# Layer norms ahead of attention and FFN: the apply step moved from VectorE to ScalarE

## The chip, the cores and the metric

One core of one Trainium2 chip. The metric is the device time of one execution in microseconds (us). Engines: PE is TensorE (PEld its weight loads), DVE is VectorE, ACT is ScalarE, POOL is GpSimd, SP is SyncE, which issues most DMAs.

## What is computed

Two decoder layers over a batch of 8 sequences of 256 tokens with 256 features, 16 heads of 16. The first layer norms ahead of each part, the second behind it and has a mixture of experts:

```python
# layer 0
h = layernorm(x, ln1_g, ln1_b); x = x + attn(h, h, causal=True)
h = layernorm(x, ln2_g, ln2_b); x = x + attn(h, x_en, causal=False)
h = layernorm(x, ln3_g, ln3_b); x = x + relu(h @ w1 + b1) @ w2 + b2
# layer 1
x = layernorm(x + attn(x, x, causal=True), ln1)
x = layernorm(x + attn(x, encoder_output, causal=False), ln2)
x = layernorm(x + moe(x), ln3)          # 8 experts, top 2
```

## The kernel before

The kernel has an attention part, up to about 890 us of the trace, and an expert part behind it. The change lies in the attention part alone.

**Calls.** An attention call is one stage (0 to 3: the four attentions of the two layers) of one lane (0 to 7: the eight sequences). The calls run in the order stage 0 of lanes 0 to 7, stage 1 of lanes 0 to 7, and so on (`ORDER`). Stages 0 and 2 are causal. Stage 1 takes its keys and values from the context `cT`, which is loaded, so only its queries need the norm. The FFN of a lane follows its stage 1.

**One call.** Its steps are: `ln` and `apply` (the norm), `T` (TensorE transposes the normed rows `h` into PSUM, ScalarE copies them to `hT` and applies the norm's gain and shift there), `q`, `k`, `v` (projections, L648 and L675; ScalarE and VectorE split Q and K into three bfloat16 parts, with GpSimd), `max` for each of 16 heads (TensorE forms scores, L698 and L702, VectorE takes their row maxima, L998 to L1001), `shift` (TensorE transposes the maxima, L709; ScalarE and VectorE copy them, L884 and L1008), `head` for each head (TensorE forms the scores again with the maxima taken off, L727, ScalarE takes the exp, L929), `mask` for each head of a causal call (GpSimd zeroes the upper triangle of `probs`, L585), `weigh` in two halves of 8 heads (TensorE multiplies `probs` by the values, L746; ScalarE copies the result to `u`, L901), then `turn`, `out_T`, `wo` and the addition to `x`. `weigh` of the first half waits for the mask of head 7, the last of its eight.

**Order.** Each engine runs its steps in an order fixed ahead of time. `plan_call` gives every step a time in units of which a call has 16 (`SLOT`), taken from the table `AT`; `run` (L369) adds a lag for each engine and kind of step (`LAG`) and sorts. So several calls interleave on every engine: while call n has its heads, call n+1 has its maxima and the norm for call n+3 or so is made. An engine that waits for a semaphore holds up all steps behind it. Nothing in the plan is measured when it runs.

**The norm.** Step `ln` on VectorE (`norm`, L945) takes two bn_stats and two bn_aggr, one for each half of the rows, into `mean_var`. Step `ln` on GpSimd (`inverse_root`, L518) waits for them, adds eps and raises to the power -0.5 into `rstd`. Step `apply` on VectorE (`apply_norm`, L963, planned at `ln` + 3.6) waits for `rstd` and writes `h` with two tensor_scalar: subtract the mean, multiply by the root (L974). The FFN has its own target `h_ffn` and its own small buffers. TensorE's `rows_T` (L633) waits in `wait_norm` (L382) for whichever step ended the norm.

The post-norms of stage 3 and the final ones have another form, in three steps (`by_three`): GpSimd also computes `offset` = -mean * root (two more small operations, L529 and L531), ScalarE's step `scale` (L844, planned at `ln` + 2.4) applies root and offset in place on `x` by two activations (L848), and GpSimd's step `gain` multiplies by the gain and adds the shift. `norm_before` (L376) finds the norm that last used the same small buffers, so that they are not overwritten early.

By these numbers the plan puts, in a norm of stage 0 (lane 5 taken): on VectorE `ln` behind the 13th of the 16 maxima of call n+1 and `apply` behind the last; on GpSimd `ln` between the masks of heads 6 and 7 of call n; on TensorE the products of the first half, the transposed maxima, heads 11 and 12, and then the transposes of `h`. Step `bias` of GpSimd (L568) adds a bias to `x`.

Of the kernel before, what the change touches and what calls it, by code (L numbers as in the profile page):

```python
# [13 lines left out]
ACT = mybir.ActivationFunctionType  # L14
# [33 lines left out]
FFN, FINAL = "ffn", "final"  # L48
# [8 lines left out]
PRE, POST = (0, 1, FFN), (3, FINAL)  # L57
# [27 lines left out]
def place_calls():  # L85

    return {call: n for n, call in enumerate(ORDER)}, {call: m for m, call in enumerate(call for call in ORDER if not CAUSAL[call[0]])}


CALL, CONTEXT = place_calls()  # L90


def by_three(lane, stage):

    return stage in POST and lane < B - 1


def plan_norm(at, lane, stage):
    return [(at, kind, lane, stage) for kind in (("ln", "scale", "gain") if by_three(lane, stage) else ("ln", "apply"))]


def plan_call(n):

    c, lane = ORDER[n]
    steps = [(AT[kind], kind, lane, c) for kind in ("T", "q", "k", "v", "bias", "shift", "turn", "out_T", "wo")]
    if c != 2:
        steps += plan_norm(AT["post_ln" if c in POST else "ln"], lane, c)
    if not CAUSAL[c] and CONTEXT[c, lane] + CONTEXTS < 2 * B:
        steps += [(AT["context"], "context", lane, c)]
    for kind in ("max", "head", "mask") if CAUSAL[c] else ("max", "head"):  # L110
        pass_of = "max" if kind == "max" else "head"
        steps += [(AT[pass_of] + PACE[pass_of] * h, kind, lane, (c, h)) for h in range(H)]
    for half in range(2):
        steps += [(AT[f"weigh{half}"], kind, lane, (c, half)) for kind in ("weigh", "out")]
    if c == 1:
        later = FFN_LATER[lane]
        steps += plan_norm(AT["ffn_ln"] + later, lane, FFN) + [(AT["ffn_T"] + later, "T", lane, FFN), (AT["ffn_bias"] + later, "bias", lane, FFN)]
        steps += [(at + later, kind, lane, j) for kind in ("up", "down") for j, at in enumerate(AT[kind])]
    elif c == CALLS - 1:
        steps += plan_norm(AT["final_ln"], lane, FINAL) + [(AT["store"], "store", lane, FINAL)]  # L120
        later = AT["later"] * (B - 1 - lane)
        steps += [(AT[kind] + later, kind, lane, FINAL) for kind in ("final_T", "router", "pick", "rank", "place", "scatter")]
        steps += [(at + later, "share", lane, i) for i, at in enumerate(AT["shares"])]
        if lane in (B - 3, B - 2):
            steps += [(AT["fill"] + later, "fill", lane, FINAL)]
    if n == 1:
        steps = [(SECOND["ln" if kind == "apply" else kind] - SLOT if kind in SECOND or kind == "apply" else at, kind, lane, arg) for at, kind, lane, arg in steps]
    return [(n * SLOT + at, kind, lane, arg) for at, kind, lane, arg in steps]
# [65 lines left out]
def attention_part(nc, t, x_rows, slots_x, ident, minus_half, eps, w1, w2, b1_expert, tile_expert, tile_source):  # L194
    with ExitStack() as ctx:
        def sb(name, shape, dt=F32):
            return ctx.enter_context(nc.sbuf_tensor(name, shape, dt))

        def ring(n, name, shape, dt=F32):
            return [sb(f"{name}{i}", shape, dt) for i in range(n)]  # L200
# [4 lines left out]
        def sem(name):  # L205
            return ctx.enter_context(nc.semaphore(name))
# [6 lines left out]
        at = 0  # L213
# [10 lines left out]
        def of_row(i):  # L224
            return row[:, i * D:(i + 1) * D]
# [3 lines left out]
        gain = {k: of_row(CALLS + 1 + i) for i, k in enumerate(POST)}  # L229
# [6 lines left out]
        x = [r[:, :, 0:D] for r in x_row]  # L236
# [6 lines left out]
        h = ring(2, "h", [P, TILES, D])  # L243
        hT = ring(2, "hT", [P, KC, S])
        h_of = {FFN: sb("h_ffn", [P, TILES, D])}
# [42 lines left out]
        stats, mean_var, var_eps, rstd, offset = ({k: sb(f"{name}_{k}", [P, TILES] + more) for k in uses} for name, more in (("stats", [6]), ("mean_var", [2]), ("var_eps", []), ("rstd", []), ("offset", [])))  # L288

        def use(stage):  # L290
            return stage if stage in uses else "main"
# [20 lines left out]
        scaled = sem("scaled")  # L312
# [38 lines left out]
        def nth(kind, lane, arg):  # L351

            return PLACE[kind, lane, arg] + 1
# [22 lines left out]
        def norm_before(lane, stage):  # L376

            same = [(other, s) for _, kind, other, s in STEPS if kind == "ln" and use(s) == use(stage)]
            at = same.index((lane, stage))
            return same[at - 1] if at and by_three(*same[at - 1]) else None  # L380

        def wait_norm(engine, lane, stage):  # L382
            if by_three(lane, stage):
                engine.wait_ge(gained, nth("gain", lane, stage))
            else:
                engine.wait_ge(h_ready, nth("apply", lane, stage))

# [9 lines left out]
        def _(sp):  # L397
# [83 lines left out]
            def store(lane, _):  # L481

                wait_norm(sp, lane, FINAL)
                sp.dma_start(x_rows[0:P * ALL_TILES, :].rearrange("(p m) d -> p m d", p=P)[:, lane * TILES:(lane + 1) * TILES, :], x[lane]).then_inc(stored, 16)
# [23 lines left out]
        def _(pool):  # L508
# [9 lines left out]
            def inverse_root(lane, stage):  # L518
                k = use(stage)
                pool.wait_ge(var_ready, nth("ln", lane, stage))  # L520
                other = norm_before(lane, stage)
                if other:
                    pool.wait_ge(scaled, nth("scale", *other))
                pool.tensor_tensor(var_eps[k][:], mean_var[k][:, :, 1], eps[:], ALU.add)
                pool.drain()
                if by_three(lane, stage):
                    pool.tensor_tensor(rstd[k][:], var_eps[k][:], minus_half[:], ALU.pow)
                    pool.drain()
                    pool.tensor_tensor(offset[k][:], mean_var[k][:, :, 0], rstd[k][:], ALU.mult)  # L529
                    pool.drain()  # L530
                    pool.tensor_tensor(offset[k][:], none[:], offset[k][:], ALU.subtract).then_inc(rstd_ready, 1)  # L531
                else:
                    pool.tensor_tensor(rstd[k][:], var_eps[k][:], minus_half[:], ALU.pow).then_inc(rstd_ready, 1)
# [53 lines left out]
            def scatter(lane, stage):  # L587
# [6 lines left out]
                for i in range(TILES):  # L594
                    for j in range(TOP):
                        pool.indirect_dma_start(slots_x, bass.IndirectOffsetOnAxis(ap=slot_of[:, j, lane * TILES + i:lane * TILES + i + 1], axis=0), x_row[lane][:, i, :], None).then_inc(scattered, 16)

            inverse_root(0, 0)
            pool.wait_ge(h_ready, 1)
            other_constants()  # L600
# [4 lines left out]
        def _(pe):  # L605
# [27 lines left out]
            def rows_T(lane, stage):  # L633
                if stage == 2:

                    pe.wait_ge(x_ready, nth("down", lane, TILES - 1))
                    src = x[lane]
                else:
                    wait_norm(pe, lane, stage)
                    src = x[lane] if stage in POST else h_of[stage] if stage == FFN else h[CALL[stage, lane] % 2]  # L640
                transpose_rows(take("T", lane, stage), src).then_inc(work_full, 1)
# [132 lines left out]
            def final_T(lane, stage):  # L774
                idle_at_end(lane, WARM_FINAL_T)
                wait_norm(pe, lane, stage)
                transpose_rows(take("final_T", lane, stage), x[lane]).then_inc(work_full, 1)
# [50 lines left out]
        def _(act):  # L828
# [15 lines left out]
            def scale(lane, stage):  # L844
                k = use(stage)
                act.wait_ge(rstd_ready, nth("ln", lane, stage))
                for i in range(TILES):
                    last = act.activation(x[lane][:, i, :], x[lane][:, i, :], ACT.Identity, scale=rstd[k][:, i:i + 1], bias=offset[k][:, i:i + 1])  # L848
                last.then_inc(scaled, 1)

            def final_T(lane, stage):
# [91 lines left out]
        def _(dve):  # L943

            def norm(lane, stage):  # L945

                if stage == 0:
                    dve.wait_ge(x_in[lane], 16)
                if stage == FFN:
                    wait_past(dve, work_full, filled("T", lane - 1, FFN) if lane else 0)  # L950
                k = use(stage)
                other = norm_before(lane, stage)
                if other:
                    dve.wait_ge(rstd_ready, nth("ln", *other))
                for i in range(TILES):
                    dve.bn_stats(stats[k][:, i, :], x[lane][:, i, :])
                dve.drain()
                for i in range(TILES):
                    dve.bn_aggr(mean_var[k][:, i, :], stats[k][:, i, :])
                dve.drain()  # L960
                dve.sem_inc(var_ready, 1)
# [661 lines left out]
```

## Time and profile before

| | us |
|---|---|
| median of 3 runs | 1222.42 |
| lowest and highest | 1221.4, 1225.18 |
| the profiled execution | 1223.96 |
| span of its trace | 1222.2 |

Rows of the trace give times from the start of the span. A row of the timeline has the start, the length, the engine, the line, the operation, out<-in, and in brackets the idle time ahead of it and what ended it. Rows with an x and a number merge neighbouring instructions of one line, and the length is that from the first's start to the last's end. Idle time of an engine that nobody waits for costs nothing.

### The profile page before, as it was taken

Reading aid. Unit: us, or ns where it says so; the run is one execution under the profiler, and the core shown is the slowest. Engines: PE = TensorE matmul, PEld = TensorE weight load, DVE = VectorE, ACT = ScalarE, POOL = GpSimd, SP = SyncE. Lnnn points to the kernel's source line nnn. Section 1 sums busy time; section 2 is a strip of 40 time slices with the busy share of each in tenths; the row PEclk is TensorE's granted clock in tenths of the full one; section 3 lists DMA queues with packets and bytes.
Section 4 is the critical chain, followed back from the end, with each engine's and each line's share of the span. In section 5 each row is a group of like instructions: output and inputs, shape, how many; then the busy total and the mean of one; then the engine's idle time right before and its main releaser. Section 6 shows DMA issues by size and latency. Waiting matters only on the chain. (4 is left out here: it accounts for less than half of the span.)

```text
span 1222.2 us, 26984 instructions
## 1 busy us (share of the span) xinstructions
PE 1092.2 (89%) x8941; PEld 900.1 (74%) x8941; DVE 823.1 (67%) x2495; ACT 729.8 (60%) x1537; POOL 513.1 (42%) x732
## 2 busy tenths in 40 slices
PE   7688889999999999998999988887879999999960
PEld 7366667768887787876777766655669999999960
DVE  2677878775655555546777777764358888888856
ACT  4355565665555455445566666544339888988942
POOL 4355555331222213334667256442242444544544
PEclk9699999999999999999999999987889999999985
DMA  7774848554344434434756645540566878887764
GB/s 176 154 118 75 118 82 108 93 84 59 43 62 65 66 53 54 71 51 56 152 86 93 92 71 92 88 84 28 201 227 204 241 231 231 248 236 232 234 185 146
DMA packets 110313, 152.35 MB, mean 125 GB/s; under 512 B 23040, under 2 KB 94976, under 8 KB 103424
## 3 DMA queue, kind: packets, MB, share of 16 engines
q1 hardware_dynamic: 99984, 138.64, 51.9%
q0 software_dynamic: 8352, 10.80, 4.5%
q10 hardware_dynamic: 1872, 1.60, 1.0%
q8 instruction: 56, 0.92, 0.4%
q14 instruction: 49, 0.40, 0.2%
HBM read 78.39 MB, written 21.62 MB: 82 GB/s over the span
## 5 line engine op out<-in xcount | busy, mean ns | idle before, releaser
L929 ACT ACTIVATE probs<-s 128x384 f32<-128x384 f32 (+1 forms) x512 | 263.7, 542 | 187.5 <-PE s L727 173.4
L1001 DVE TENSOR_REDUCE neg_max<-s 128x2 f32<-128x512 f32 x256 | 169.2, 689 | 94.8 <-PE s L702 89.8
L727 PE MATMUL s<-q_stack,k_stack 98*128 98x256 bf16 (+1 forms) x1024 | 177.1, 263 | 17.4 <-ACT probs L929 16.3
L585 POOL TENSOR_SCALAR_AFFINE_SELECT probs<-probs 128x256 f32<-128x256 f32 x256 | 101.1, 407 | 174.0 <-ACT probs L929 174.0
L998 DVE CUSTOM_DVE_ANT_0 s<-s,mask_qk 128x256 f32<-128x256 f32 x256 | 114.0, 445 | 83.8 <-PE s L699 77.8
L727 PEld LDWEIGHTS s<-q_stack,k_stack 98*128 98x128 bf16 x1024 | 90.8, 99 | 42.9 <-ACT probs L929 27.3
L746 PE MATMUL pv<-probs,v 128*32 128x256 f32 (+1 forms) x2048 | 115.2, 367 | 2.0 <-POOL probs L585 1.8
L1363 PE MATMUL moe<-rows_hi,e_w_hi 128*128 128x256 f32 x368 | 104.1, 283 | 4.1 <-DVE rows_lo L1474 4.1
L702 PE MATMUL s<-k_stack,q_stack 96*128 96x256 bf16 x512 | 98.2, 276 | 10.0 <-DVE neg_max L1001 8.3
L1363 PE MATMUL moe<-e_w_hi,e_hidden_hi 128*128 128x256 f32 x368 | 104.8, 285 | 0.0
L1363 PE MATMUL moe<-rows_hi,e_w_lo 128*128 128x256 f32 x368 | 103.6, 281 | 0.0
L1363 PE MATMUL moe<-rows_lo,e_w_hi 128*128 128x256 f32 x368 | 103.5, 281 | 0.0
L1363 PE MATMUL moe<-e_w_lo,e_hidden_hi 128*128 128x256 f32 x368 | 103.0, 280 | 0.0
L1363 PE MATMUL moe<-e_w_hi,e_hidden_lo 128*128 128x256 f32 x368 | 102.9, 280 | 0.0
L1478 DVE TENSOR_TENSOR e_hidden_lo<-e_hidden,e_hidden_hi 128x512 fp32r<-128x512 f32 x92 | 77.5, 843 | 35.7 <-ACT e_hidden_hi L1438 34.3
L648 PE MATMUL work<-hT,w_qk 128*128 128x256 f32 x384 | 93.8, 389 | 7.6 <-ACTq L841 6.9
L746 PEld LDWEIGHTS pv<-probs,v 128*32 128x32 f32 x2048 | 62.2, 112 | 43.1 <-issue 18.9
L698 PE MATMUL s<-k_stack,q_stack 96*128 96x256 bf16 x256 | 72.3, 283 | 23.4 <-DVE neg_max L999 16.4
L1311 POOL DMA_INDIRECT x_rows<-result,token x46 | 81.8, 1779 | 25.2 <-issue 24.9
L999 DVE CUSTOM_DVE_ANT_0 s<-s,mask_qk 128x128 f32<-128x128 f32 x256 | 84.7, 331 | 0.0
L648 PEld LDWEIGHTS work<-hT,w_qk 128*128 128x128 f32 x384 | 70.9, 193 | 18.6 <-ACTq L841 7.5
L1435 ACT ACTIVATE e_hidden<-moe,e_b 128x256 f32<-128x256 f32 x184 | 75.8, 462 | 11.2 <-PE moe L1363 11.1
(195 smaller groups left out, 2638.5 us busy)
## 6 DMA issues: line engine op xcount, KB each, us to landing
w<-in_expert_w SPq DMA_DIRECT2D x26, 1024.0 KB, 5.1
k_stack<-k_part SPq DMA_DIRECT2D x192, 128.0 KB, 4.1
e_w<-in_expert_w SPq DMA_DIRECT2D x24, 1024.0 KB, 5.4
q_stack<-q_part SPq DMA_DIRECT2D x180, 128.0 KB, 5.9
rows<-slots_x SPq DMA_DIRECT2D x25, 256.0 KB, 2.7
slots_x<-filler SPq DMA_DIRECT2D x8, 518.0 KB, 4.2
cT<-in_context SPq DMA_DIRECT2D x16, 256.0 KB, 5.3
e_b<-in_expert_b SPq DMA_DIRECT2D x24, 128.0 KB
```

Of the source, the lines that this page charges most:

```text
L585: pool.affine_select(out=blocks, in_=blocks, compare_op=ALU.is_ge, fill=0.0, base=0, pattern=[[0, TILES], [1, P]], channel_multiplier=-1). ...
L648: last = pe.matmul(dst[:, half * S:(half + 1) * S], w[:, k, half * P:(half + 1) * P], src[:, k, :], start=(k == 0), stop=(k == KC - 1))
L702: last = pe.matmul(dst[:, qt * S:(qt + 1) * S], q[:, qt * P:(qt + 1) * P], k, start=True, stop=True)
L727: last = pe.matmul(dst[:, kt * S:kt * S + S - q0], k[:, kt * P:(kt + 1) * P], q[:, q0:S], start=True, stop=True)
L746: last = pe.matmul(pv[32 * j:32 * j + 32, g * S + q0:(g + 1) * S], v[n % 3][:, kt, hd, :], probs[hd][:, kt * S:kt * S + S - q0], start=(kt ...
L929: act.activation(probs[hd][:, 0:width], s2[hd % 2][:, 0:width], ACT.Exp, scale=SCALE).then_inc(probs_ready, 1)
L998: dve.tensor_tensor_reduce(src[:, 0:S], src[:, 0:S], mask_qk[:].rearrange("p b s -> p (b s)"), -1.0, -MASKED, ALU.add, ALU.min, neg_max[:, ...
L999: dve.tensor_tensor_reduce(src[:, S:S + P], src[:, S:S + P], mask_qk[:, 1, :], -1.0, -MASKED, ALU.add, ALU.min, neg_max[:, 0, hd:hd + 1]). ...
L1001: dve.tensor_reduce(neg_max[:, :, hd], src[:].rearrange("p (t s) -> p t s", t=TILES), AX_X, ALU.max, negate=True).then_inc(s1_free, 1)
L1311: pool.indirect_dma_start(x_rows, bass.IndirectOffsetOnAxis(ap=token[i][:, m:m + 1], axis=0), result[i][:, m, :], None, compute_op=ALU.add ...
L1363: last = pe.matmul(dst, lhs[a], rhs[b], start=first and m == 0, stop=end and m == 2)
L1478: dve.tensor_tensor(hidden_lo[i][:, 2 * q:2 * q + 2, :], hidden[:, 2 * q:2 * q + 2, :], hidden_hi[i][:, 2 * q:2 * q + 2, :].bitcast(F32), ...
```

## The change

A second predicate, `by_act`, takes in `by_three` and also the norms ahead of the calls of the first layer (stage 0 for lanes 2 to 7, stage 1 for all lanes) and ahead of the FFN. Such a norm that is not `by_three` has the steps `ln` and `scale`, and no `apply`: GpSimd computes root and offset, ScalarE writes `h` (or `h_ffn`) from `x` by two activations with the root as scale and the offset as bias. TensorE waits for `scaled` instead of `h_ready`. VectorE keeps the moments. The two first norms of the kernel (lanes 0 and 1 of stage 0) stay as they are. The planned times are not changed: `scale` lies 2.4 units behind `ln`, where `apply` lay 3.6 behind it on VectorE's queue. On ScalarE's queue it comes between the exps of heads 9 and 10 in stages 0 and 1, and in the FFN of lanes 1 to 7 between the first copy of `u` and the last `hidden` activations of the lane before.

```diff
+def by_act(lane, stage):
+    return by_three(lane, stage) or stage in PRE and (stage != 0 or lane > 1)
 def plan_norm(at, lane, stage):
-    return [... for kind in (("ln", "scale", "gain") if by_three(lane, stage) else ("ln", "apply"))]
+    return [... for kind in (("ln", "scale", "gain") if by_three(lane, stage) else ("ln", "scale") if by_act(lane, stage) else ("ln", "apply"))]
 # norm_before
-            return same[at - 1] if at and by_three(*same[at - 1]) else None
+            return same[at - 1] if at and by_act(*same[at - 1]) else None
 # wait_norm
+            elif by_act(lane, stage):
+                engine.wait_ge(scaled, nth("scale", lane, stage))
 # inverse_root of GpSimd: root, then offset = -(mean * root)
-                if by_three(lane, stage):
+                if by_act(lane, stage):
                     pool.tensor_tensor(rstd[k][:], var_eps[k][:], minus_half[:], ALU.pow)
                     pool.drain()
                     pool.tensor_tensor(offset[k][:], mean_var[k][:, :, 0], rstd[k][:], ALU.mult)
                     pool.drain()
                     pool.tensor_tensor(offset[k][:], none[:], offset[k][:], ALU.subtract).then_inc(rstd_ready, 1)
 # scale of ScalarE
-                    last = act.activation(x[lane][:, i, :], x[lane][:, i, :], ACT.Identity, scale=rstd[k][:, i:i + 1], bias=offset[k][:, i:i + 1])
+                    dst = x[lane] if stage in POST else h_of[stage] if stage == FFN else h[CALL[stage, lane] % 2]
+                    last = act.activation(dst[:, i, :], x[lane][:, i, :], ACT.Identity, scale=rstd[k][:, i:i + 1], bias=offset[k][:, i:i + 1])
```

## Rows read from the trace of the kernel before

**Rows 1.** The page's first part: busy us, share of span, instructions of each engine.
```profile
PE 1092.2 (89%) x8941; PEld 900.1 (74%) x8941; DVE 823.1 (67%) x2495; ACT 729.8 (60%) x1537; POOL 513.1 (42%) x732
```

**Rows 2.** Busy time by stretch: us, then each engine, clock, DMA share, GB/s.
```profile
110.00:215.00 105.00, 95.21 (x896) 72.59 (x897) 82.00 (x358) 61.05 (x140) 57.99 (x116) 1.00 0.64 95
...
320.00:420.00 100.00, 100.00 (x720) 80.56 (x719) 55.05 (x109) 53.34 (x112) 21.05 (x26) 1.00 0.41 59
```

**Rows 3.** TensorE's waits, 110 to 215 us: us in total, times, longest.
```profile
PE s L698 <- DVE neg_max L999: 2.7, 8, 0.3
PE work L648 <- ACTq L841: 2.4, 3, 0.8
...
PE work L630 <- DVE h L974: 1.1, 5, 0.2
```

**Rows 4.** Timeline of GpSimd at the norm of lane 6, stage 0.
```profile
130.09 0.71 POOL L533 TENSOR_TENSOR rstd_main<-var_eps_main,minus_half 128x2 f32<-128x2 f32 x1
130.77 1.13 POOL L585 TENSOR_SCALAR_AFFINE_SELECT probs<-probs 128x256 f32<-128x256 f32 x3
```

**Rows 5.** Timeline of TensorE in the same stretch.
```profile
131.33 1.51 PE L746 MATMUL pv<-probs,v 128*32 128x256 f32 x32
132.98 0.39 PE L709 MATMUL work<-ident,neg_max 128*16 128x128 f32 x2
...
133.93 0.66 PE L630 MATMUL work<-ident,h 128*128 128x128 f32 x4 [0.23 <-DVE h L974]
...
135.73 1.99 PE L648 MATMUL work<-hT,w_qk 128*128 128x256 f32 x8 [0.81 <-ACTq L841]
```

**Rows 6.** Timeline of ScalarE in the same stretch.
```profile
131.44 0.49 ACT L929 ACTIVATE probs<-s 128x384 f32<-128x384 f32 x1 [0.30 <-PE s L727]
133.40 0.37 ACT L884 ACTIVATE neg_max_T<-work 16x256 bf16<-16x256 f32 x1 [1.48 <-PE work L709]
...
134.62 1.02 ACT L837 ACTIVATE hT<-work,columns 128x256 f32<-128x256 f32 x2
```

**Rows 7.** Line L974, the apply: duration in ns, min/median/max.
```profile
L974 DVE TENSOR_SCALAR h<-x,mean_var_main,rstd_main x32: 399/411/1254, 6.2 to 357.6; 128x256 f32<-128x256 f32 x32
L974 DVE TENSOR_SCALAR h_ffn<-x,mean_var_ffn,rstd_ffn x16: 401/878/1272, 260.9 to 496.1; 128x256 f32<-128x256 f32 x16
```

**Rows 8.** Timeline of GpSimd at a norm of stage 3, with offset.
```profile
601.35 0.71 POOL L527 TENSOR_TENSOR rstd_main<-var_eps_main,minus_half 128x2 f32<-128x2 f32 x1
...
602.54 0.19 POOL L531 TENSOR_TENSOR offset_main<-none,offset_main 128x2 f32<-128x2 f32 x1
```

**Rows 9.** Timeline of ScalarE at the same norm.
```profile
605.53 1.10 ACT L848 ACTIVATE x<-x,offset_main,rstd_main 128x256 f32<-128x256 f32 x2
```

**Rows 10.** Timeline of TensorE at the norm of lane 3, stage 0.
```profile
67.43 1.51 PE L746 MATMUL pv<-probs,v 128*32 128x256 f32 x32 [0.22 <-POOL probs L585]
68.86 0.39 PE L709 MATMUL work<-ident,neg_max 128*16 128x128 f32 x2
```

**Rows 11.** Timeline of ScalarE at the FFN's norm of lane 4.
```profile
393.66 0.57 ACT L901 ACTIVATE u<-pv 128x512 f32<-128x512 f32 x1
394.85 0.84 ACT L916 ACTIVATE hidden<-work,columns 128x256 f32<-128x256 f32 x2 [0.62 <-PE work L812]
395.87 0.66 ACT L839 ACTIVATE hT<-work 128x256 f32<-128x256 f32 x2 [0.18 <-issue]
```

**Rows 12.** Timeline of TensorE in the same stretch.
```profile
395.53 0.60 PE L630 MATMUL work<-ident,h_ffn 128*128 128x128 f32 x4
...
396.19 3.62 PE L819 MATMUL work<-w,hidden 128*128 128x256 f32 x16
```

**Rows 13.** Timeline of TensorE at the FFN's norm of lane 0.
```profile
260.60 0.66 PE L630 MATMUL work<-ident,h 128*128 128x128 f32 x4 [0.81 <-DVE h L974]
...
262.51 0.66 PE L630 MATMUL work<-ident,h_ffn 128*128 128x128 f32 x4 [1.03 <-DVE h_ffn L974]
```

**Rows 14.** Timeline of GpSimd in the same stretch.
```profile
260.14 0.70 POOL L533 TENSOR_TENSOR rstd_ffn<-var_eps_ffn,minus_half 128x2 f32<-128x2 f32 x1
```

More of the change, by code:

```diff
@@ L95, in by_three @@
     return stage in POST and lane < B - 1
+def by_act(lane, stage):
+    return by_three(lane, stage) or stage in PRE and (stage != 0 or lane > 1)
 def plan_norm(at, lane, stage):
-    return [(at, kind, lane, stage) for kind in (("ln", "scale", "gain") if by_three(lane, stage) else ("ln", "apply"))]
+    return [(at, kind, lane, stage) for kind in (("ln", "scale", "gain") if by_three(lane, stage) else ("ln", "scale") if by_act(lane, stage) else ("ln", "apply"))]
 def plan_call(n):
```

## The prediction

> **What bounds the kernel now.** I read the page first, then the busy times by stage, then who waits for whom, then single calls in order of time. TensorE is busy 89% of the span, VectorE 67%, ScalarE 60% [rows 1]. The change touches only the part before 500 us: calls of stages 0 and 1 and the FFN. In steady stage 0 (110 to 215 us) TensorE stands idle 9.8 of 105 us, VectorE is busy 82.0; from 320 to 420 us (stage 1 with the FFN, then the first calls of stage 2) TensorE has no idle left, VectorE is busy 55.1 and ScalarE 53.3 of 100 [rows 2]. So a microsecond freed on VectorE is worth something only where TensorE waits for that very microsecond. TensorE's waits for `h` in 110 to 215 us are 1.1 us in five calls, 0.22 each; it waits 0.8 in each stage 0 call for ScalarE's `hT`, and 0.3 at a time for VectorE's maxima [rows 3].
>
> One steady call shows the order (norm of lane 6, stage 0). GpSimd takes the inverse root from 130.09 to 130.80 and then three masks in a row from 130.77 [rows 4]; the first of these is head 7 of the call whose heads are being weighed, it ends near 131.15, and TensorE's products with the values, which wait for that mask, start at 131.33 [rows 5]. Then come the transposes of the maxima at 132.98, the transposes of `h` at 133.93 after 0.23 of waiting, and the projection of K at 135.73 after 0.81 of waiting [rows 5]. ScalarE meanwhile does the exp of head 10 at 131.44, then idles 1.48 us until the maxima are transposed, and starts `hT` at 134.62 without a gap [rows 6]. This shape repeats in eight norms: lanes 3 to 7 of stage 0 and lanes 0 to 2 of stage 1.
>
> **The change, part by part.** It moves 22 norms (6 of stage 0, 8 of stage 1, 8 of the FFN).
>
> *VectorE loses* two tensor_scalar per norm: 28 at a median of 411 ns and 16 at 878 ns [rows 7], 11.5 + 14.0 = 25.5 us, and with them its wait for the root. Nearly all of it is beside the path: in the steady call the next thing of VectorE (rest of the maxima) waits for ScalarE's copy of 133.40 [rows 6], which ends at 133.77, about when the apply ended (`h` is taken up at 133.93 [rows 5]). What is on the path is TensorE's wait for `h`: 0.22 per call in the eight calls.
>
> *ScalarE gains* two activations per norm. Not shown with `h` as their target; the same activation in place on `x` in stage 3 takes 1.10 us a pair [rows 9], 24.2 us in all. Only the target differs, so I bound it by 0.84 (the pair of `hidden`, as wide [rows 11]) and by 1.36, as far on the other side, and take 1.10, the row that does the same arithmetic. It stands ahead of the exp of head 10. Here first the rows: an activation is slower than the tensor_scalar beside it, 0.55 against 0.41 us [rows 7, 9], though not than the one into `h_ffn`. The Trainium skill (ScalarE: Activation LUTs, section Rules for kernel authors) says so as a rule, to put add and multiply on VectorE and not on ScalarE; by that rule the change loses, and the rival that carries it is the second below. In the steady call the cover holds: the offset is ready at 131.47 (next part), the pair ends at 132.6, head 10 near 133.1, and ScalarE's next work waits until 133.40 [rows 6]. TensorE's next use of head 10's bank comes after the transposes of the maxima. So the pair costs nothing here; without that cover it would cost 1.1.
>
> *GpSimd gains* two small operations and two drains per norm, mean times root and its negative. Stage 3's norms show them: the root ends at 602.06, the second operation at 602.73 [rows 8], so 0.67 us each, 14.7 in all. Behind them on GpSimd's queue stands, in the eight calls, the mask of head 7, for which TensorE's products with the values wait. TensorE has no spare time there: it starts 0.15 to 0.2 us after the mask in the steady call [rows 4, 5], and in lane 3 it already waits 0.22 for it [rows 10]. So these products start 0.65 us later (0.67 less the small overlap with which the next mask starts). From there I follow the call. The gap of 0.14 between the end of the products (132.84) and the transposes of the maxima [rows 5] is taken up, and the two then overlap by some 0.08 as in lane 3, where 67.43 + 1.51 lies past 68.86 [rows 10]: 0.65 - 0.14 - 0.08 = 0.43 is left. ScalarE's copy, exp, copy and `hT` hang on these transposes, one behind the other without a gap [rows 6], so `hT` and the projection of K come 0.43 later too; that the transposes of `h` no longer wait gives nothing back, because `hT` was not waiting for them. In lane 3, with no gap to take up, it is 0.65. In stage 1 the keys come from the context, K's projection does not wait for `hT`, and the 0.22 of waiting for `h` is given back: 0.43 - 0.22 = 0.21. Nothing later in the call refunds it, since VectorE, ScalarE and GpSimd are all fed by TensorE again after K's projection. Sum: 4 x 0.43 + 0.65 + 3 x 0.21 = 3.0 us.
>
> *The FFN* (lanes 1 to 7). The pair follows the copy of `u`, which ends at 394.23, and so runs to 395.3 or 395.25 with overlap; the last `hidden` activations start 0.4 to 0.5 later than their 394.85 [rows 11]. They used to end at 395.69, and their reader on TensorE starts at 396.19 [rows 12]: 0.50 less the drain of about 0.15 (seen as the 0.18 ahead of `hT` [rows 11]) leaves 0.35. So it just fits or costs 0.1; I take 0 and keep 0.48 as the other end. The transposes of `h_ffn`, at 395.53 [rows 12], come 0.2 after the pair. In lane 0 TensorE waits 0.81 for `h` of stage 1 and 1.03 for `h_ffn` [rows 13]. The first wait goes, but the second grows by as much: the root ends at 260.84 [rows 14], plus 0.67 plus 1.10 is 262.6, against 262.51: a cost of 0.14 with the semaphore's way.
>
> *The other new waits*: ScalarE for the offset (behind it head 10 and the copy of the maxima, costed above), VectorE's moments for GpSimd's last norm and GpSimd's root for ScalarE's last pair, both done a call earlier: nothing. Lane 2 of stage 0 ends in a wait for a DMA and gains nothing.
>
> **Sum.** 3.0 + 0.14 = 3.1 us later. The profiled execution took 1223.96 us (span 1222.2), 1.5 above the median of 1222.42; added to its own time that is 1227.1, and on the median 1225.5.
>
> **Rivals.**
> 1. *Faster: VectorE was what TensorE waited for.* If the masks are not held up, only the removed waits count: 8 x 0.22 and 0.81 + 1.03 in lane 0, 3.6 us: 1218.8. For it speaks that VectorE is busy 78% of stage 0 [rows 2]; against it, that GpSimd's order puts the root directly ahead of head 7's mask, and that the 0.81 of waiting for `hT` stays [rows 5]. The Trainium skill (Perfetto Trace Analysis, section Optimizing Scalar/DVE Operations) would move work to ScalarE if VectorE is saturated; the 55.1 of 100 above [rows 2] says it is not where most of these norms lie.
> 2. *Slower: ScalarE becomes late in the FFN.* If the 0.35 us of slack is not there, seven FFNs pay 0.48 each (3.4 us), and if the gap of 0.14 doesn't help, the eight calls pay up to 0.65 (5.2). It decides from the point at which the last `hidden` comes after TensorE's second set of transposes. 3.1 + 3.4 = 6.5: 1228.9; with both, 8.7: 1231.1.
> 3. *No change: GpSimd's 0.65 is swallowed* by waits for VectorE's maxima later in each call (0.3 at a time [rows 3]): 1222.4. Against it: VectorE itself waits for TensorE in the same stretch, so it is shifted along.
>
> **How the numbers follow.** Forecast 1225.5 (1223.5 to 1227.5): 0.47. Slower rival 0.25, no change 0.17, faster rival 0.11. Range: the bounds of forecast, the third and most of the second, 1220.5 to 1230.5. About 0.3%, 3.7 us, is what a measurement of this kernel can tell from no change; the forecast lies just inside. A third of the forecast's case and nearly all of the second rival lie above: slower 0.36. Half of the first rival lies below: faster 0.05. Same 0.59.
>
> **What would show it.** Right: products with the values 0.65 us later behind the root in the eight calls, with a wait for the mask ahead of them; no wait of TensorE for VectorE's `h`; calls of stage 0 some 0.4 us longer; from 300 us on the same pace as before. Wrong: products starting as soon as before (rival 1 or 3), or TensorE waiting for `hidden` (rival 2); a granted clock that rises at another time early in the span would overrule all of this.

## The result and the profile after

The changed kernel takes 1226.75 us (median of 20 runs, 1222.44 to 1231.06) beside 1224.22 us of the kernel before (20 runs): ratio 1.0025, 95% interval 1.0015 to 1.0035, which is 1.8 to 4.3 us slower. The forecast was 3.1 us slower; its 1225.5 us stood on the first three runs of the kernel before (1222.42), so the differences are to be compared and not the times. In a second comparison the ratio was 1.0024 (1.001 to 1.0038). Ratios here and below leave out slow runs (2179.87 us in the first experiment, 1239.54 and 1591.05 of the kernel before beside it) and need not be the quotient of two medians.

The page's first part and the busy times by stretch, of the changed kernel (columns as in [rows 1, 2]):

```profile
PE 1092.9 (89%) x8941; PEld 901.1 (73%) x8941; DVE 795.4 (65%) x2451; ACT 749.2 (61%) x1581; POOL 519.1 (42%) x776
...
110.00:215.00 105.00, 93.15 (x884) 71.50 (x882) 76.00 (x349) 63.83 (x147) 59.45 (x125) 1.00 0.62 93
320.00:420.00 100.00, 100.00 (x719) 80.73 (x718) 48.10 (x101) 57.98 (x122) 23.87 (x38) 1.00 0.40 58
```

VectorE lost 27.7 us of work over the span (25.5 was worked out), ScalarE gained 19.4 (24.2 was worked out; a new pair takes 1.08 or 1.09 us in the rows below, close to the 1.10 forecast, so the difference lies elsewhere in ScalarE's busy time) and GpSimd 6.0 (its drains are not counted as busy, so this is less than the 14.7 us by which its queue grew). TensorE does the same work and idles 2.1 us more between 110 and 215 us. Its waits there, of the changed kernel:

```profile
PE pv L753 <- POOL probs L592: 3.8, 9, 0.9
PE s L705 <- DVE neg_max L1007: 3.1, 9, 0.4
PE work L655 <- ACTq L848: 2.7, 3, 0.9
```

Beside [rows 3] the wait for VectorE's `h` is gone. The wait of the products with the values for GpSimd's mask stood in the same view of the kernel before as

```profile
PE pv L746 <- POOL probs L585: 0.6, 4, 0.2
```

Those four are products of the second half, 0.15 each, and they are still there; the five new waits are products of the first half, 0.57 to 0.59 each and 0.88 in lane 6. The norm of lane 6, stage 0, in the changed kernel, on GpSimd, then TensorE, then ScalarE (the timelines of [rows 4 to 6]):

```profile
133.11 0.71 POOL L534 TENSOR_TENSOR rstd_main<-var_eps_main,minus_half 128x2 f32<-128x2 f32 x1
133.97 0.19 POOL L536 TENSOR_TENSOR offset_main<-mean_var_main,rstd_main 128x2 f32<-128x2 f32 x1
134.31 0.19 POOL L538 TENSOR_TENSOR offset_main<-none,offset_main 128x2 f32<-128x2 f32 x1
134.45 1.13 POOL L592 TENSOR_SCALAR_AFFINE_SELECT probs<-probs 128x256 f32<-128x256 f32 x3
```
```profile
135.01 1.51 PE L753 MATMUL pv<-probs,v 128*32 128x256 f32 x32 [0.88 <-POOL probs L592]
136.45 0.39 PE L716 MATMUL work<-ident,neg_max 128*16 128x128 f32 x2
...
137.00 0.61 PE L637 MATMUL work<-ident,h 128*128 128x128 f32 x4
...
139.07 1.99 PE L655 MATMUL work<-hT,w_qk 128*128 128x256 f32 x8 [0.90 <-ACTq L848]
```
```profile
134.54 1.09 ACT L856 ACTIVATE h<-x,offset_main,rstd_main 128x256 f32<-128x256 f32 x2 [0.73 <-POOL offset_main L538]
135.53 0.47 ACT L937 ACTIVATE probs<-s 128x384 f32<-128x384 f32 x1
136.87 0.37 ACT L892 ACTIVATE neg_max_T<-work 16x256 bf16<-16x256 f32 x1 [0.87 <-PE work L716]
137.15 0.46 ACT L937 ACTIVATE probs<-s 128x384 f32<-128x384 f32 x1
137.52 0.57 ACT L909 ACTIVATE u<-pv 128x512 f32<-128x512 f32 x1
138.00 0.99 ACT L844 ACTIVATE hT<-work,columns 128x256 f32<-128x256 f32 x2
```

From the start of the root to the start of the masks it is 1.34 us where it was 0.68 [rows 4], 0.66 more. The products start 0.56 behind the masks as before, but TensorE now waits 0.88 for them (0.3 of this is peculiar to lane 6, where VectorE's moments came late: see the last section). Against the kernel before they start 3.68 us later here, the transposed maxima 3.47, the transposes of `h` 3.07, K's projection 3.34 [rows 5]. Read downward: 0.21 of the delay is taken up in the old gap, 0.40 because nobody waits for `h`, and 0.27 comes back between the transposes of `h` and K's projection, which still waits for `hT` (0.90 for 0.81).

So that single calls can be compared, the next table takes from each trace the start of the transposed maxima in each call, less that in the kernel before, and shows by how much this difference grows from call to call (us). A line is named by the norm that is made in the call.

| norm made in the call | changed | changed again | offset alone | root behind mask again | before, root behind mask | before, second trace |
|---|---|---|---|---|---|---|
| lane 4, stage 0 | +0.81 | +0.93 | +0.84 | -0.07 | -0.07 | 0.00 |
| lane 5 | +0.16 | +0.16 | +0.40 | -0.28 | -0.04 | 0.00 |
| lane 6 | +0.68 | +0.68 | +0.44 | +0.03 | -0.03 | +0.03 |
| lane 7 | +0.31 | +0.32 | +0.41 | -0.12 | -0.03 | 0.00 |
| lane 0, stage 1 | +0.32 | +0.32 | +0.43 | -0.12 | -0.04 | +0.01 |
| lane 1 | +0.21 | +0.21 | +0.40 | -0.22 | -0.04 | +0.01 |
| lane 2 | +0.33 | +0.33 | +0.52 | -0.20 | -0.04 | +0.01 |
| lane 3 | -0.31 | -0.31 | -0.13 | -0.31 | -0.05 | +0.01 |

Two traces of one kernel agree within 0.03 us a call from lane 5 on. That is far finer than the times of whole runs, which spread over several us.

### The profile page after: what moved, and what is told of

Read it like the earlier page. It is cut to its first block and busy times, and to the rows that moved or that the text cites. A ratio compares the mean times of both kernels' runs of the same rounds, so it can differ in the third digit from the quotient of the medians.

```text
span 1228.0 us, 27083 instructions
## 1 busy us (share of the span) xinstructions
PE 1092.9 (89%) x8941; PEld 901.1 (73%) x8941; DVE 795.4 (65%) x2451; ACT 749.2 (61%) x1581; POOL 519.1 (42%) x776
## 5 line engine op out<-in xcount | busy, mean ns | idle before, releaser
L1486 DVE TENSOR_TENSOR e_hidden_lo<-e_hidden,e_hidden_hi 128x512 fp32r<-128x512 f32 x92 | 74.9, 814 | 40.0 <-ACT e_hidden_hi L1446 38.7
L1311 POOL TENSOR_TENSOR result<-result,share 128x512 f32<-128x512 f32 x23 | 30.3, 1315 | 121.0 <-issue 96.7
```

Source lines behind the costliest of these rows:

```text
L1486: dve.tensor_tensor(hidden_lo[i][:, 2 * q:2 * q + 2, :], hidden[:, 2 * q:2 * q + 2, :], hidden_hi[i][:, 2 * q:2 * q + 2, :].bitcast(F32), ...
```

## The experiments

**Theory M**: the loss is GpSimd's 0.67 us ahead of the mask of head 7. **Theory S**: it is ScalarE's pair of activations.

**Root and offset behind the mask** (only the order of GpSimd changes, in the eight norms made in causal calls):

```diff
-       "gpsimd": {"mask": 0.6, "bias": 1.5, "ln": 0, ...
+       "gpsimd": {"mask": 0.6, "bias": 1.5, "ln": 0.15, ...
```

> The changed kernel with GpSimd's lag for the step ln raised from 0 to 0.15 units: only in the eight norms made during causal calls, root and offset now come behind the mask of head 7 instead of ahead of it. Everything else as in the changed kernel. Theory M (the cost is GpSimd's 0.67 us ahead of that mask): TensorE's products with the values no longer wait for the mask, T no longer waits for h, so the steady call gets 0.3 us shorter than in the changed kernel and at least as short as before: ratio to before 0.9980 to 1.0000 (1221.8 to 1224.2). Theory S (the cost is ScalarE's pair of activations): still 1.0025, since the pair is the same or later.

Measured: 1222.09 us, ratio to before 0.9980 (0.9965 to 0.9994). It was run a second time:

> The changed kernel with the root behind the mask once more, beside the kernel before with the same reordering: 0.998 to 0.9995 of before. Per call its trace should again show T 0.4 us earlier against the products with the values and K's projection 0.27 later against T, a net 0.12 us shorter call in stage 0 and 0.2 in stage 1.

Measured: 1221.09 us, ratio 0.9982 (0.9966 to 0.9997). GpSimd and TensorE at lane 6 in that second run:

```profile
129.57 0.41 POOL L592 TENSOR_SCALAR_AFFINE_SELECT probs<-probs 128x256 f32<-128x256 f32 x1 [0.69 <-ACT probs L937]
129.97 0.19 POOL L531 TENSOR_TENSOR var_eps_main<-mean_var_main,eps 128x2 f32<-128x2 f32 x1
```
```profile
131.24 1.51 PE L753 MATMUL pv<-probs,v 128*32 128x256 f32 x32
132.90 0.39 PE L716 MATMUL work<-ident,neg_max 128*16 128x128 f32 x2
...
133.45 0.61 PE L637 MATMUL work<-ident,h 128*128 128x128 f32 x4
...
135.53 1.99 PE L655 MATMUL work<-hT,w_qk 128*128 128x256 f32 x8 [0.90 <-ACTq L848]
```

The mask goes into time in which GpSimd waited for the moments (0.73 us in the kernel before), and the root follows at once. The head was not finished through all of that time: the mask itself waits 0.69 for its exp. In the kernel before with the same order (next experiment) the root starts some 0.3 us later for it, measured against the call, and no later call is delayed by it. The products no longer wait. ScalarE's pair is still there and costs nothing: theory S falls, and this version is faster than both kernels. Not all of its lead is the calls': this trace stands 2.55 us ahead of the kernel before at 300 us, and 1.51 of it come at lane 0's FFN, where a stretch at half the granted clock is absent (last section).

**The kernel before with the same order**, to see whether the reordering alone did it (the same diff on the kernel before):

> The kernel before with the same reordering as in the first experiment (GpSimd's root behind the mask of head 7 in the eight norms), VectorE still applies all norms. Theory M: TensorE hardly waited for that mask in the kernel before (0.22 us in lane 3, about nothing in the other seven), so the reordering alone is worth 0 to 0.5 us: ratio 0.9995 to 1.0000, steady call as in the kernel before within 0.05 us, T still waiting 0.2 us for h. Rival (the first experiment won by the reordering and not by the move to ScalarE): 0.998 as there, and calls 0.1 to 0.2 us shorter.

Measured: 1223.25 us, ratio 0.9988 (0.9974 to 1.0002), so no difference that can be told. By the table it gains 0.03 to 0.07 us a call, and in lane 3, one call ahead of the table, 0.21, where TensorE waited 0.22 for the mask [rows 10] (but two traces of the kernel before differ by 0.25 in that call). With the move and the reordering the calls gain 0.12 in stage 0 and 0.2 in stage 1, so the move alone is worth about 0.08 and 0.17: the part of the change that was meant to help is there, and small. From lane 3's call to the end of the table the traces gain 1.27 us with the move and 0.35 without it. Here too the stretch at half the granted clock at lane 0's FFN is absent, which gives this trace another 1.69.

**GpSimd's part alone** (kernel before, VectorE applies all norms; the result of the two operations is read by nobody; the lines that define `by_act` and `unread` are left out here):

```diff
                     pool.tensor_tensor(rstd[k][:], var_eps[k][:], minus_half[:], ALU.pow).then_inc(rstd_ready, 1)
+                    if by_act(lane, stage):
+                        pool.drain()
+                        pool.tensor_tensor(unread[:], eps[:], minus_half[:], ALU.mult)
+                        pool.drain()
+                        pool.tensor_tensor(unread[:], none[:], unread[:], ALU.subtract)
```

> The kernel before, with two small GpSimd operations and two drains added behind the root in the same 22 norms; their result is read by nobody, VectorE applies the norm as before. Theory M: as slow as the changed kernel, ratio 1.0015 to 1.0035, products with the values 0.65 us later in the eight norms, steady call 0.3 to 0.45 us longer. Theory S: 1.000, since ScalarE has no new work.

Measured: 1225.53 us, ratio 1.0002 (0.999 to 1.0015). TensorE at lane 6:

```profile
134.79 1.51 PE L757 MATMUL pv<-probs,v 128*32 128x256 f32 x32 [0.60 <-POOL probs L596]
136.23 0.39 PE L720 MATMUL work<-ident,neg_max 128*16 128x128 f32 x2
...
137.13 0.66 PE L641 MATMUL work<-ident,h 128*128 128x128 f32 x4 [0.18 <-DVE h L985]
```

The calls answer as theory M wants: 0.40 to 0.44 longer each, the wait for the mask without any new work on ScalarE. They also add up roughly: 0.41 to 0.43 for GpSimd less about 0.1 for the move is the changed kernel's 0.31. The time of the whole does not answer as expected: its interval only touches the expected range at 1.0015. Part of the reason: this kernel's trace stands 4.89 us behind the kernel before ahead of lane 0's FFN and only 2.36 behind it. There it has no stretch of half the granted clock (1.7 of the 2.5 us, last section), and TensorE waits 0.18 instead of 1.03 for `h_ffn`, because VectorE's two operations took 0.73 us where they took 1.58 in the kernel before (there an addition of GpSimd ran beside them, 260.80 to 261.98 us). The verdict on M rests on the calls, not on this ratio.

**The FFN alone:**

```diff
-    return by_three(lane, stage) or stage in PRE and (stage != 0 or lane > 1)
+    return by_three(lane, stage) or stage == FFN
```

> The changed kernel with only the eight FFN norms moved to ScalarE; stages 0 and 1 as before. Theory M: no causal mask stands behind these norms, so 0.9995 to 1.0005. Theory S (ScalarE late for the last hidden activations, 0.48 us in seven FFNs): 1.0015 to 1.003.

Measured: 1223.76 us, ratio 0.9998 (0.9983 to 1.0013). In its trace the calls of lanes 1 to 6's FFNs are as long as in the kernel before within 0.01 us, and lane 7's is not longer. The FFN's norms of these lanes cost nothing on ScalarE. Lane 0's costs 0.46 there, in a trace whose half stretch at this place begins earlier (260.6 us).

**The pair done twice**, to measure ScalarE's cover:

```diff
+                for turn in range(2 if stage in PRE else 1):
+                    if turn:
+                        act.drain()
                     for i in range(TILES):
                         ...
```

> The changed kernel with ScalarE's pair of activations (and a drain between) done twice in the 22 norms: 1.1 to 1.3 us more on ScalarE each. Theory M with the cover as computed: in the steady calls head 10 then ends about 0.3 us past the point at which ScalarE was waiting for the transposed maxima (it idles 0.87 there in the changed kernel's trace), so these calls lose 0.2 to 0.5 us each; in the FFN the cover of about 0.35 us is used up, and lanes 1 to 7 lose 0.7 to 1.2 us each, 5 to 8 in all: in total 7 to 12 us over the changed kernel, ratio to before 1.008 to 1.012. If ScalarE has far more room than I worked out: 1.0025 as the changed kernel.

Measured: 1241.04 us, ratio 1.0132 (1.011 to 1.0153), above the expected range. In the steady calls the second pair costs 0.2 us more, in lane 7 0.47 (0.2 to 0.5 was expected), but each FFN now loses 1.5 us (lanes 1 to 3) or 1.17 (lanes 4 to 7), where 0.7 to 1.2 was expected. ScalarE and TensorE at the FFN of lane 4:

```profile
404.97 2.24 ACT L859 ACTIVATE h_ffn<-x,offset_ffn,rstd_ffn 128x256 f32<-128x256 f32 x4
407.12 0.81 ACT L927 ACTIVATE hidden<-work,columns 128x256 f32<-128x256 f32 x2
```
```profile
407.26 0.66 PE L637 MATMUL work<-ident,h_ffn 128*128 128x128 f32 x4 [0.74 <-ACT h_ffn L859]
```

TensorE waits first for `h_ffn` itself: at its transposes TensorE's delay has grown by 0.90. Another 0.27 is lost ahead of and in the products that read `hidden`, where the profile names no wait; that the late `hidden`, the only term that I had costed, brings it is likely and not shown. So the cover in the FFN is thin: one pair fits, a second pair is paid in full.

**Lane 3 and the clock.** In the changed kernel the calls of lanes 2 and 3 lose more than the mask explains. TensorE at lane 3, changed kernel (before: [rows 10]):

```profile
68.39 2.36 PE L753 MATMUL pv<-probs,v 128*32 128x256 f32 x32 [0.88 <-POOL probs L592]
70.68 0.60 PE L716 MATMUL work<-ident,neg_max 128*16 128x128 f32 x2
```

The products take 2.36 instead of 1.51 us. By stretch, the kernel before, then its second trace, then the changed kernel (the eighth number, behind the five engines, is the granted clock):

```profile
64.00:75.00 11.00, 8.22 (x79) 6.02 (x78) 7.72 (x37) 6.09 (x14) 5.20 (x12) 1.00 0.48 108
```
```profile
64.00:75.00 11.00, 8.10 (x79) 5.82 (x80) 7.72 (x37) 6.05 (x14) 5.17 (x11) 1.00 0.42 90
```
```profile
64.00:75.00 11.00, 7.73 (x68) 5.33 (x69) 5.13 (x29) 6.38 (x14) 5.20 (x13) 0.84 0.33 44
```

TensorE ran at 1.2 instead of 2.4 GHz for 3.4 us of this, from 68.9 us on (a half stretch, below). Several runs were to show whether the wait for the mask brings it. First, lanes 2 and 3 left to VectorE (`lane > 3` in the predicate):

> The changed kernel with the norms of lanes 2 and 3 of stage 0 left to VectorE. In the changed kernel's trace lane 3's call loses 1.84 us: 0.62 to the mask and 0.85 in products that run at half the granted clock from 69.3 to 72.7 us, a stretch that the trace of before has not got there. Theory M with the clock as its consequence (the wait for the mask lets the clock fall): no half stretch at 69 us, lane 3 as before, 1.8 us less than the changed kernel: ratio to before 1.0010. Rival (the clock fell by chance, or from something earlier): the half stretch is still there and only 0.6 to 1.0 us comes back: ratio 1.0017 to 1.0020.

Measured: 1226.38 us beside 1225.06 of the kernel before, ratio 1.0001 (0.9976 to 1.0026), too wide to tell 1.0010 from 1.0020. The trace has no half stretch between 60 and 75 us, but its first half stretch (the one that begins at 31 to 34 us in every trace) was shorter, 17.1 instead of 20.5 us, so nothing is settled by it. Second, the changed kernel again:

> The changed kernel once more, beside the others on one chip. Theory M: ratio 1.0015 to 1.0035, steady call 0.3 us longer. For the half granted clock from 69.3 us: if it follows from lane 3's wait for the mask, it is there again; if it came by chance with the first half stretch (20.5 us long there and in the kernel before's trace, 17.1 in three of the four experiments), it goes with the length of that one.

Measured: 1227.74 us, ratio 1.0024 (1.001 to 1.0038). The half stretch is there (from 66 us, clock 0.84 between 64 and 75 us) although the first one was 17.1 us long this time. Third, the mask ahead of the root in lane 3 alone:

```diff
+       ... ("ln", 3, 0): 0.15,     (the lag of this one step of GpSimd; the line that looks it up is left out)
```

> The changed kernel with GpSimd's root and offset behind the mask of head 7 in lane 3's norm of stage 0 alone; the other seven as in the changed kernel. Two traces of the changed kernel show some 1.5 us lost at lane 3's transposed maxima and 2.4 to 2.6 us by the next call's, against 0.65 and 1.1 that the wait for the mask explains; both have TensorE at half the granted clock for 3.4 us there. If the wait for the mask brings the half clock: no such stretch after lane 3's products, nothing lost in lane 3, and 0.4 us lost by the next call's transposed maxima; about 2 us less than the changed kernel, ratio to before 1.000 to 1.0015. If the half clock comes without the wait: the stretch is there again and only 0.65 us comes back, ratio 1.0015 to 1.002.

Measured: 1224.55 us, ratio 1.0010 (0.9993 to 1.0028), inside what was expected if the wait matters, and too wide to rule the other out. Its trace does have a half stretch, from 65.2 us, that begins ahead of lane 3's products and with no wait for the mask. The call of lane 3 is 0.16 shorter than in the kernel before all the same, and the next one 0.38 longer, as expected. But 1.5 us of what the trace is ahead of the changed kernel's come at lane 0's FFN (last section), so the ratio says little of lane 3. So one more trace of it and one of the kernel before:

> The same kernel as the one just ahead, one more trace of the early clock: the same as told there.

> The kernel before, one more trace of the early clock: no half stretch between 60 and 75 us if that follows from the wait for the mask, whichever length the first half stretch has. The half stretch at 263 us, which that kernel's first trace has and the traces of two kernels with the same waits there have not, may be there or not.

Measured, one run each: 1222.21 us without a half stretch between 60 and 75 us; the kernel before 1224.43 us without one. Over all traces: with a wait of 0.56 to 0.90 us for the mask in lane 3 a half stretch between 60 and 75 us is there in 4 of 4 (changed twice, offset alone, pair doubled), without such a wait in 2 of 9. In three of the four it begins 0.5 to 0.6 us behind the start of the products that had waited, in the fourth (pair doubled) 1.5 us before the wait, and in the two of nine ahead of the products too. So it often goes with the wait, but it also comes ahead of it and without it: that the wait causes it is not shown.

## Why the prediction was right, and where its steps were off

- **The mask.** Predicted 0.65 us later products in eight norms. Measured, against TensorE's step just ahead of them, 0.62 to 0.66 in seven of them, 0.95 in lane 6 (below). Right, and shown from both sides in the calls: added alone it costs, taken away it gives back.
- **What is left of it in a call.** Predicted 0.43 in stage 0. Measured 0.31 to 0.32 in lanes 4 and 7 by K's projection, 0.17 in lane 5 and 0.67 in lane 6: 1.47 for the four, where 1.72 was forecast. With GpSimd's part alone it is 0.40 to 0.44, the predicted size. The step that was off: I let `hT` follow ScalarE's queue without a gap and so refunded nothing for `h`. In fact `hT` started 134.62 in the kernel before because the transposes of `h` ended only at 134.59 [rows 5, 6]; without that wait it follows the copy of `u` 0.48 us after its start, not 0.57. With what changes behind it, about 0.12 a call is refunded (the delay of 3.47 at the transposed maxima of lane 6 is 3.34 at K's projection).
- **Stage 1.** Predicted 0.21 a norm. K's projection grows from 3.65 to 4.33 us behind before over lanes 0 to 2: 0.23 each.
- **Lane 3.** Predicted 0.65. 1.76 by K's projection in the trace: 4.33 in all at the end of the eight calls, less 0.42 that stood there ahead of lane 3, 1.47 for lanes 4 to 7 and 0.68 for stage 1. This term was mis-sized: the price of a wait of 0.65 us was taken at full clock, and in this place the lower clock came on top. It is also the least certain, since two traces of the kernel before differ by 0.5 us by there, and the 0.42 may be such a difference.
- **The FFN.** Predicted nothing in lanes 1 to 7. Rows of the changed kernel at lane 4, ScalarE then TensorE:

```profile
398.54 1.08 ACT L856 ACTIVATE h_ffn<-x,offset_ffn,rstd_ffn 128x256 f32<-128x256 f32 x2
399.52 0.80 ACT L924 ACTIVATE hidden<-work,columns 128x256 f32<-128x256 f32 x2
```
```profile
399.93 0.60 PE L637 MATMUL work<-ident,h_ffn 128*128 128x128 f32 x4
...
400.59 3.62 PE L826 MATMUL work<-w,hidden 128*128 128x256 f32 x16
```

  Both of TensorE's steps lie exactly 4.40 us behind [rows 12], as all calls from 290 to 490 us do. `hidden` is 0.27 us later relative to them and fits.
- **Lane 0's FFN.** Predicted that the first wait goes and the second grows, +0.14. In the changed kernel:

```profile
263.97 0.60 PE L637 MATMUL work<-ident,h 128*128 128x128 f32 x4
...
267.02 1.12 PE L637 MATMUL work<-ident,h_ffn 128*128 128x128 f32 x4 [2.00 <-ACT h_ffn L856]
```

  Against [rows 13] the delay falls by 0.97 and rises by 1.15. By the next call 0.07 is left. (Of the 0.14, 0.10 follow from the rows; the rest, for the semaphore, was a guess.)
- **The rivals.** The faster one fell because the mask was held up and the wait for `hT` stayed; even with the mask not held up the calls give 1.3 us of the 1.8 that it counts for them, 0.35 of it by the order alone, and at lane 0's FFN the 0.81 of waiting for `h` goes but the wait for `h_ffn` is 2.00 where it was 1.03. The slower one, ScalarE late in the FFN, did not happen, though the doubled pair shows that it was close. The third fell too: K's projection carries its delay into the next call's products within 0.06 us, but for 0.14 in lane 5.

By these terms about 4.0 us are lost at the end of the attention part in the trace (4.33 and 0.07, less 0.4 given back in and after lane 7's FFN). This trace is of a slower run than most, 1229.72 us beside a median of 1226.75, and the kernel before varies as well; the runs as a whole give 1.8 to 4.3. The path and the wait of the forecast were right. That its 3.1 lies so close to the 2.5 us between the medians owes something to luck: it was 0.25 too much in lanes 4 to 7 and 1.1 too little in lane 3, and how often the lower clock of lane 3 comes in the runs without a trace is not known.

## What to carry to other kernels

Moving work to another engine moves its preparation too: find what is queued behind each added small operation, not only behind the large one. Here 0.67 us of two-column arithmetic ahead of a mask cost more than the 25 us freed on VectorE gave. Before such a move, look for a place in the order where the engine only waits (GpSimd waited 0.73 us for the moments while the next head to mask was being finished), and put the gating step into it; here that turned 0.25% slower into 0.2% faster, of which some 1.5 us (0.12%) came with TensorE's clock at another place and not from the calls.

## What was not expected of the hardware

- The first half-clock stretch of TensorE (from 31 to 34 us on) was 20.5 us long in six traces and 17.1 in seven, and it differed between two traces of the same kernel (changed: 20.5 and 17.1; root behind the mask: 17.1 and 20.5). The short one brought the FFN-only kernel's trace 2.7 us ahead by lane 3, long before its first edit takes effect. This alone can spread the times of one kernel by that much.
- At lane 0's FFN the granted clock falls for 3.4 us in some kernels and not in others: 0.86 or 0.87 between 260 and 272 us in the kernel before (twice), the changed kernel (twice), the FFN alone and the pair doubled, 1.00 with the root behind the mask (twice), in the kernel before with that order, with the offset alone, with lanes 2 and 3 left to VectorE, and with lane 3 alone reordered (twice). Each kernel traced twice did the same both times. It is worth 1.5 to 1.7 us, and all the kernels without it are helped by it in comparison with the kernel before; what decides it is open. Here are the kernel before, then the root behind the mask again:

```profile
260.00:272.00 12.00, 10.12 (x72) 7.45 (x76) 7.35 (x14) 7.58 (x16) 3.61 (x4) 0.86 0.08 21
```
```profile
260.00:272.00 12.00, 10.10 (x84) 7.70 (x85) 6.32 (x11) 9.23 (x19) 5.20 (x8) 1.00 0.19 50
```

- At lane 6 of stage 0 VectorE stood 0.43 us between the two halves of the moments, with nothing in the profile that it waited for, in all seven traces of the kernels that move the six norms of stage 0 (changed, root behind the mask and lane 3 alone reordered, twice each, and the pair doubled), and in none of the other six, among them the one with lanes 2 and 3 left to VectorE. In the changed kernel it is the 0.36 us by which that call exceeds its neighbours; with lanes 2 and 3 left to VectorE the call loses 0.34, as they do. Its cause is open.
